# Second layer-norm statistics taken per gathered tile instead of per block

**Trace summary.** One profiled execution on the slowest core, in us unless ns is written; L12 is line 12 of the kernel. 1 busy time (PEld: TensorE's weight loads), 2 busy tenths in 40 slices (PEclk: granted clock), 3 DMA queues, 4 the chain that ended last, 5 costly groups with the idle time before them and its releaser, 6 DMA issues.

```text
span 225.1 us, 3706 instructions
## 1 busy us (share of the span) xinstructions
PE 174.8 (78%) x824; PEld 124.8 (55%) x825; DVE 165.1 (73%) x511; ACT 103.1 (46%) x271; POOL 145.3 (65%) x144
## 2 busy tenths in 40 slices
PE   0349789689798988603189999999999999999930
PEld 0233475556667548402146777777777776776720
DVE  3897999999999798799436667666777676666620
ACT  2578679596967973238023323232323232232200
POOL 1294997978888672051471777777777777777550
PEclk9999999696978898555559999999999999999985
DMA  6688669497875854032041233333332333333200
GB/s 200 200 278 297 219 202 314 125 339 206 302 245 170 253 149 140 4 113 84 24 119 51 71 96 100 106 93 102 104 95 73 107 108 95 106 94 77 73 11 0
DMA packets 20727, 31.19 MB, mean 139 GB/s; under 512 B 2558, under 2 KB 14342, under 8 KB 20712
## 3 DMA queue, kind: packets, MB, share of 16 engines
q1 hardware_dynamic: 16520, 21.27, 29.1%
q0 software_dynamic: 3744, 9.51, 14.4%
q10 hardware_dynamic: 448, 0.23, 0.4%
HBM read 22.45 MB, written 9.47 MB: 142 GB/s over the span
## 4 chain that ended last, share of the span: by engine, by line
DVE 30%; PE 25%; issue 16%; POOL 15%; DMA 6%; ACT 4%; POOLq 1%; SPq 1%; DVEq 0%; ACTq 0%
POOL shared L441 10%; PE bank L770 8%; DVE sv L884 6%; POOL out L447 5%; DVE sk L884 5%; DMA shared<-x_rows,get_id 5%; DVE six L864 4%; PE bank L790 3%; PE bank L659 3%; DVE six L922 3%; PE bank L674 2%; DVE yt L894 2%; PE bank L684 2%; PE bank L746 2%; PE bank L696 2%
## 5 line engine op out<-in xcount | busy, mean ns | idle before, releaser
L770 PE MATMUL bank<-wgu,ngt 128*128 x156 | 54.9, 476 | 0.1
L447 POOL DMA_INDIRECT out<-ob,put_id x39 | 39.8, 1021 | 18.8 <-issue 11.6
L441 POOL DMA_INDIRECT shared<-x_rows,get_id x39 | 38.1, 978 | 19.3 <-issue 9.4
L790 PE MATMUL bank<-wdn,hht 88*128 x156 | 40.1, 380 | 0.0
L1051 DVE TENSOR_SCALAR ng<-shared 128x256 f32 (+1 forms) x39 | 18.9, 484 | 20.5 <-DMA shared<-x_rows,get_id 20.2
L618 ACT ACTIVATE ngt<-bank 128x256 f32<-128x256 f32 x39 | 15.0, 384 | 41.1 <-PE bank L746 41.0
L770 PEld LDWEIGHTS bank<-wgu,ngt 128*128 128x128 f32 x156 | 27.6, 196 | 9.9 <-issue 1.9
L696 PE MATMUL bank<-kc,shared 128*128 128x128 f32 x64 | 13.5, 379 | 20.3 <-ACT shared L548 20.3
L625 ACT ACTIVATE sg<-bank 128x176 f32<-128x176 f32 x39 | 12.4, 318 | 35.0 <-PE bank L770 35.0
L790 PEld LDWEIGHTS bank<-wdn,hht 88*128 88x128 f32 x156 | 26.5, 190 | 2.4 <-issue 0.2
L1062 DVE TENSOR_TENSOR hh<-bank,sg 128x176 f32<-128x176 f32 x39 | 13.1, 335 | 16.6 <-ACT sg L625 16.4
(11 more groups left out here) (102 smaller groups left out, 299.3 us busy)
## 6 DMA issues: line engine op xcount, KB each, us to landing
x_rows<-row SPq DMA_DIRECT2D x8, 532.0 KB, 3.9
shared<-ctx_t SPq DMA_DIRECT2D x8, 512.0 KB, 5.5
shared<-x_t SPq DMA_DIRECT2D x8, 512.0 KB, 4.6
shared<-x SPq DMA_DIRECT2D x7, 512.0 KB, 3.5
wgu<-gate_up_t SPq DMA_DIRECT2D x8, 352.0 KB, 6.0
wdn<-down_t SPq DMA_DIRECT2D x8, 176.0 KB
shared<-x_rows,get_id POOLq DMA_INDIRECT x39, 2.8
out<-ob,put_id POOLq DMA_INDIRECT x39, 2.5
```

What stands on the lines that cost most here:

```text
L441: pool.indirect_dma_start(out=xg[:, n, :], out_offset=None, in_=scratch, in_offset=bass.IndirectOffsetOnAxis(ap=get_id[:, n:n + 1], axis=0 ...
L447: pool.indirect_dma_start(out=out, out_offset=bass.IndirectOffsetOnAxis(ap=put_id[:, n:n + 1], axis=0), in_=ob[n % 4][:, :], in_offset=Non ...
L770: last = nc.tensor.matmul(gu_ps[k % 2][:, 0:2 * I], ngt[k][:, g, :], wgu_flat[:, g, bass.ds(at, 2 * I)], start=(g == 0), stop=(g == G - 1))
L790: last = nc.tensor.matmul(o_ps[k % 2][:, 0:C], hht[k][:, a, :], wdn_flat[:, a, bass.ds(at, C)], start=(a == 0), stop=(a == 1))
```

**Timings so far.**

| what | value |
|---|---|
| median of three runs | 228.37 us |
| the profiled execution's own time | 227.52 us |
| its span in the trace | 225.1 us |
| PE, DVE, ACT, POOL busy, share of the span | 78%, 73%, 46%, 65% |
| 50 to 60 us (blocks): PE, DVE, ACT, POOL busy of 10 us | 8.69, 9.79, 7.80, 8.36 |
| 140 to 180 us (experts): PE, DVE, ACT, POOL busy of 40 us | 40.00, 27.31, 12.68, 30.66 |
| gather L441, scatter L447 on POOL, mean of 39 | 978 ns, 1021 ns |
| the last gather starts at | 204.17 us |
| the last scatter on POOL | 217.41 us, 0.99 us long |
| second statistics L922 and joins L929 of a block, 64.25 and 65.74 us | 1.39 us and 0.38 us |
| POOL addition 128x512, L388; POOL memset 128x8, L422 | 1269 ns; 113 ns |
| idle time on POOL between two DMA issues | 0.30 us |

**Task.**

```python
x = x + wkv(w, u, layernorm(x), ctx)          # a scan over 64 tokens of a sequence
n = layernorm(x)                              # the second normalisation
logits = n @ router_w.T
expert, weight = argmax(logits), softmax(top2(logits))[0]
x = x + weight * (silu(n @ gate[expert]) * (n @ up[expert])) @ down[expert]
```

**Change tried.** The scratch rows lose the mean and the inverse root. In the expert stage VectorE takes the moments of each gathered tile, eight tiles ahead, and joins them; the scales of the first three tiles come from ScalarE (logarithm and exponential), the others from a power on GpSimd, for one, two, two and then four tiles at a time. The gathers run 12 tiles ahead over eight semaphores, where it was seven over four. The copy of the transposed hidden values moves from VectorE to ScalarE. ScalarE's table for Silu is loaded after the first three scales.

```diff
-ROW = C + 2 + 8
-MEAN, RSTD, TOP = C, C + 1, C + 2
+ROW = C + 8
+TOP = C
+GROUP = 4
+SLOTS = 2 * GROUP
...
             def gather(n):
-                wait(pool, ng_ready[n % 4], n // 4)
+                wait(pool, six3_ready, n - SLOTS + 1)
...
+            def inverse_root(a, b, count):
+
+                pool.wait_ge(var3_ready, count)
+                nc.gpsimd.tensor_tensor(rstd3[:, a:b], var3[:, a:b], half_power[:, 0:b - a], ALU.pow)\
+                    .then_inc(rstd3_ready, 1)
...
-            LEAD = 7
+            LEAD = 12
+            pool.wait_ge(half_ready, 1)
             for n in range(LEAD):
                 gather(n)
+                if n == 6:
+                    inverse_root(3, 4, 1)
+                if n == 7:
+                    inverse_root(4, 6, 2)
+                if n == 9:
+                    inverse_root(6, 8, 3)
             for n in range(TILES):
                 if n + LEAD < TILES:
                     gather(n + LEAD)
+                g = (n + 6) // GROUP
+                if n % GROUP == 2 and g < GROUPS:
+                    a = GROUP * (g % 2)
+                    inverse_root(a, a + min(GROUP, TILES - GROUP * g), g + 2)
                 scatter(n)
...
-                if active(s, 4) and early:
-                    ln2(before4)
                 if active(s, 3):
                     evacuate(before3, 0)
-                if active(s, 4) and early:
-                    rstd2(before4)
-                if active(s, 3):
                     evacuate(before3, 1)
...
-            def step3(t, s):
+            def step3(t, s, odd, pair):
                 if live(s, 2):
                     evacuate3(ahead(t, 2))
                 if live(s, 1):
                     silu(ahead(t, 1))
-
+                evacuate_h(t)
+
+            first_rstd(0)
+            first_rstd(1)
             evacuate3((0, 0))
+            first_rstd(2)
+            nc.scalar.preload_act_table(ACT.Silu)
             evacuate3((0, 1))
             silu((0, 0))
...
                 if active(s, 4):
                     keep_logits(back(t, 4, 2))
-                    stats2(back(t, 4, 2))
...
-            stats2_half(final, 1)
-            stats2_join(final)
...
+            def moments(t, odd, pair):
+
                 i, k = t
-                wait(dve, xg_in[k], 16 * (i + 1))
+                at, n = GROUP * odd + k, 4 * i + k
+                wait(dve, xg_in[at], 16 * (pair + 1))
+                wait(dve, mv3_ready, n - SLOTS + 1)
+                vec.bn_stats(six3[:, at, :], rows_of(t)[:, 0:C]).then_inc(six3_ready, 1)
...
+            def step3(t, s, odd, pair):
...
                 if live(s, 3):
-                    normalise3(ahead(t, 3))
+                    normalise3(ahead(t, 3), odd if t[1] == 0 else 1 - odd)
                 if live(s, -2):
                     finish(back(t, 2, 4))
+                for tile, half, nth in new:
+                    moments(tile, half, nth)
                 if live(s, 1):
-                    hidden(ahead(t, 1))
-                evacuate_h(t)
+                    hidden(ahead(t, 1), new)
+                for tile, half, _ in new:
+                    join(tile, half)
...
+                if s is None or s > 3:
+                    if t[1] == 3 and live(s, 8):
+                        with_eps(GROUP * odd, GROUP * odd + GROUP, 4 * t[0] + 11, t[0] + 2)
```

More of the change, by code:

```diff
@@ L31 @@
 ROUNDS = (TILES + 3) // 4
-ROW = C + 2 + 8
-MEAN, RSTD, TOP = C, C + 1, C + 2
+ROW = C + 8
+TOP = C
+GROUP = 4
+SLOTS = 2 * GROUP
+GROUPS = (TILES + GROUP - 1) // GROUP
 PAD_ID = 2 * TOK
@@ L139, in build @@
         nmr1 = two("nmr1", [P, JT])
-        six2 = two("six2", [P, JT, 6])
-        lnv2 = two("lnv2", [P, JT])
         logit = sb("logit", [P, NT, E])
@@ L183, in four @@
             return [sb(f"{name}{k}", shape, dt) for k in range(4)]
+        six3 = sb("six3", [P, SLOTS, 6])
+        mv3 = sb("mv3", [P, SLOTS, 2])
+        var3 = sb("var3", [P, SLOTS])
+        lnv3 = sb("lnv3", [P, GROUP])
+        rstd3 = sb("rstd3", [P, SLOTS])
+        half_power = sb("half_power", [P, GROUP])
         ng = four("ng", [P, C])
@@ L209, in build @@
             "const_in", "wu_in", "rw_in", "wgu_in", "wdn_in"))
-        fills_ready, decay_ready = (sem(n) for n in ("fills_ready", "decay_ready"))
+        fills_ready, decay_ready, half_ready = (sem(n) for n in ("fills_ready", "decay_ready", "half_ready"))
         setup_v, exp_wu_ready, diag_ready, rwt_tr, rwt_ready = (sem(n) for n in (
@@ L223, in build @@
             "rows_ready", "rows_read", "logit_ready", "logit_read"))
-        six2_ready, mv2_ready, lnv2_ready, rstd2_ready = (sems(n, 2) for n in (
-            "six2_ready", "mv2_ready", "lnv2_ready", "rstd2_ready"))
         route_v, hot_ready, rank_ready, lo_ready, at_hi_ready, num_hi_ready = (sem(n) for n in (
@@ L230, in build @@
             "off_lo_ready", "off_sq_ready", "at_lo_dve", "at_lo_act", "id_ready", "table_ready", "word_ready"))
-        xg_in, ng_ready, ngt_tr, ngt_ready, gu_ready, sg_ready, hh_ready = (sems(n, 4) for n in (
-            "xg_in", "ng_ready", "ngt_tr", "ngt_ready", "gu_ready", "sg_ready", "hh_ready"))
+        xg_in = sems("xg_in", SLOTS)
+        six3_ready, mv3_ready, var3_ready, lnv3_ready, rstd3_act, rstd3_ready = (sem(n) for n in (
+            "six3_ready", "mv3_ready", "var3_ready", "lnv3_ready", "rstd3_act", "rstd3_ready"))
+        ng_ready, ngt_tr, ngt_ready, gu_ready, sg_ready, hh_ready = (sems(n, 4) for n in (
+            "ng_ready", "ngt_tr", "ngt_ready", "gu_ready", "sg_ready", "hh_ready"))
         z_ready = sems("z_ready", 4)
@@ L263, in ahead @@
             i, k = t
-            return (i, k + n) if k + n < 4 else (i + 1, k + n - 4)
+            return (i + (k + n) // 4, (k + n) % 4) if k + n >= 4 else (i, k + n)
+        ACT_TILES = 3
         def run_blocks(step, first, last):
@@ L276, in run_tiles @@
             for s in range(8):
-                step((s // 4, s % 4), s)
-            with eng.Fori(0, (whole - 3) // 2) as two_rounds:
-                for i in (two_rounds * 2 + 2, two_rounds * 2 + 3):
+                step((s // 4, s % 4), s, s // 4, 0)
+            with eng.Fori(0, (whole - 5) // 2) as two_rounds:
+                for odd, i in enumerate((two_rounds * 2 + 2, two_rounds * 2 + 3)):
                     for k in range(4):
-                        step((i, k), None)
-            for s in range(4 * (whole - 1), TILES):
-                step((s // 4, s % 4), s)
+                        step((i, k), None, odd, two_rounds + 1)
+            for s in range(4 * (whole - 3), TILES):
+                step((s // 4, s % 4), s, s // 4 % 2, s // 8)
         LO_DVE, LO_ACT = ((0, 7), (7, 14), (14, 21)), ((21, 27), (27, 32))
@@ L344, in store @@
                 i, h = t
-                wait(sp, rstd2_ready[h], i + 1)
+                wait(sp, rows_read[h], 2 * i + 2)
                 wait(sp, logit_read[h], i + 1)
@@ L439, in gather @@
             def gather(n):
-                wait(pool, ng_ready[n % 4], n // 4)
+                wait(pool, six3_ready, n - SLOTS + 1)
                 pool.indirect_dma_start(
                     out=xg[:, n, :], out_offset=None, in_=scratch,
-                    in_offset=bass.IndirectOffsetOnAxis(ap=get_id[:, n:n + 1], axis=0)).then_inc(xg_in[n % 4], 16)
+                    in_offset=bass.IndirectOffsetOnAxis(ap=get_id[:, n:n + 1], axis=0)).then_inc(xg_in[n % SLOTS], 16)
+            def inverse_root(a, b, count):
+                pool.wait_ge(var3_ready, count)
+                nc.gpsimd.tensor_tensor(rstd3[:, a:b], var3[:, a:b], half_power[:, 0:b - a], ALU.pow)\
+                    .then_inc(rstd3_ready, 1)
             def scatter(n):
@@ L474, in evacuate @@
                 nc.scalar.activation(row[h][:, 2 * q:2 * q + 2, 0:C], rows_ps, ACT.Copy).then_inc(rows_read[h], 1)
[L476 to L487, removed]
             def exp_k(t, g):
@@ L552, in step @@
             def step(t, s):
-                before, before2, before3, before4 = (back(t, n, 2) for n in range(1, 5))
+                before, before2, before3 = (back(t, n, 2) for n in range(1, 4))
                 if active(s, 2):
@@ L578, in step @@
                     normalise(t)
-                early = s < STEPS - 2
-                if active(s, 4) and early:
-                    ln2(before4)
                 if active(s, 3):
                     evacuate(before3, 0)
-                if active(s, 4) and early:
-                    rstd2(before4)
-                if active(s, 3):
                     evacuate(before3, 1)
-                if not early:
-                    ln2(before4)
-                    rstd2(before4)
             exp_wu()
@@ L597, in _ @@
             run_blocks(step, 1, STEPS)
-            nc.scalar.preload_act_table(ACT.Silu)
             act.wait_ge(at_hi_ready, 1)
@@ L627, in silu, with first_rstd, evacuate_h @@
                 nc.scalar.activation(th[k][:, :], z[k][:, :], ACT.Tanh, scale=0.5).then_inc(th_ready[k], 1)
```

(99 more changed lines are left out.)

**Predicted.** GpSimd was taken to pace the expert stage, ScalarE's loop to limit the block stage. Net +6 us in the expert stage, with savings of 0.5 and 1.1 us about +4 us, gave 232.0 us, range 225.0 to 237.0.

**After the run.** Change in run time: +4.8%.

| | before | after |
|---|---|---|
| median of four runs each | 227.87 us | 239.26 us |
| ratio, 95% interval | | 1.048 (1.039 to 1.058) |
| profiled execution's own time, and its span | 227.52, 225.1 us | 240.60, 238.7 us |
| first gather starts | 109.49 us | 109.64 us |
| last gather starts | 204.17 us | 204.50 us |

The change makes the kernel 4.8% slower, some 11 us. In these two executions everything up to the first gather takes the same time; from there to the end it is 115.6 us before (225.1 - 109.49) and 129.1 us after. Of the ten executions of the kernel without the powers, in the first experiment, one took 375.43 us; it is in the slow state and is left out of that kernel's ratio.

What follows compares the result with a forecast made beforehand.

Steps and rivals of the forecast that it cites:

- The direction: Whole kernel: slower, chance 0.60, against 0.24 for within 1% and 0.16 for faster.
- the place: Expert stage: the loss was to arise here, net +6 us, about +4 us with the two savings elsewhere.
- GpSimd set the pace: Expert stage: GpSimd's gather and scatter take 2.61 us per tile, TensorE can do one in 2.49 us.
- the power's price: Expert stage, GpSimd: 0.5 us per power with its issue, ten before the last gather, 5 us.
- GpSimd's early wait: Expert stage: the change fills this wait of 4.42 us with five more gathers.
- The tail: Expert stage, after the last gather: needed eight tiles ahead, not three, so five more tiles at 2.49 us, 12.5 us.
- The blocks: Block stage: 1.77 us per block leaves VectorE, but ScalarE's loop of 9.89 us has no slack; 0.5 us saved, no more.
- The routing saving: Routing chain: the last two statistics and their joins leave the place ahead of the table of tile numbers, 1.1 us saved.

Runs made afterwards that it cites:

- the first experiment: The changed kernel with GpSimd's powers left out, VectorE writing a straight line, 1.5 - var/2, in place of the inverse root: 226.22 us, ratio to before 0.997.

**Why the prediction was wrong in size.**

The forecast was slower, 232.0 us, in a range of 225.0 to 237.0; 239.26 us came out. The direction and the place were right, the sum was not.

**The main cause.** GpSimd was already slower per tile than TensorE: its gather and scatter take 2.61 us, TensorE's work 2.49 us. The forecast took this to mean that GpSimd set the pace before the change. The trace of before shows otherwise: the gathers run seven tiles ahead, and from the third tile up to 187.31 us TensorE's transposes stayed 2.49 us apart, but for one interval of 2.61 us. Only behind that did late rows stretch four intervals to between 2.76 and 2.91 us, 1.35 us in all. The first of them:

```profile
187.31 0.38 PE L746 MATMUL bank<-kc,ng 128*128 128x128 f32 x2
190.22 0.44 PE L746 MATMUL bank<-kc,ng 128*128 128x128 f32 x2 [0.20 <-DVE ng L1051]
```

The change gives GpSimd eleven powers, which it must run in order between its DMA issues. With them it needs 2.85 to 2.89 us per tile, and now TensorE waits in every round up to the last gather. With the powers left out and everything else of the change kept, the kernel took 226.22 us, the same as before (ratio 0.997, 0.993 to 1.001); with the powers executed into a tile that nobody reads, it took 236.74 us (ratio 1.046, 1.040 to 1.051). So 10.5 us of the loss are what the powers take of GpSimd's time, with the early waits in front of them, whether their answer is used or not. What waiting for the answer adds is not shown apart from noise: the changed kernel's own ratio is 1.048 (1.039 to 1.058), and one trace of each gives 2.3 us (129.1 against 126.8 us from the first gather to the end). The rest of the change, the statistics on VectorE and the copy on ScalarE among it, comes to 0.5 us in the same count (116.1 against 115.6).

**The step that failed: the power's price.** The prediction put a power with its issue at 0.5 us, as an estimate between a memset of 0.11 us and an addition of 128x512 at 1.27 us, and had ten of them before the last gather: 5 us. With these 5 us the last gather was to come 6 us earlier, so without powers 11 us earlier. The 11 us were right: with the powers left out the last gather started 83.6 us after the first, where it was 94.7 us before the change. With the powers it was 94.9 us, so they and their waits took 11.2 us instead of 5. The power of 128x4 took 1.05 us, as long as a whole gather. Nine powers and not ten stand ahead of the last gather: six of four columns, 6.3 us, and three early ones of one and two columns, which took 0.57, 0.81 and 0.81 us. The tenth comes right behind it, in the timeline after:

```profile
204.50 0.98 POOL L451 DMA_INDIRECT shared<-x_rows,get_id  x1 [0.30 <-issue]
205.49 1.05 POOL L458 TENSOR_TENSOR rstd<-var,half_power 128x4 f32<-128x4 f32 x1
```

**A cost left out: the wait of the early powers.** The prediction had the five additional gathers fill GpSimd's early wait of 4.42 us. But a power among those gathers waits for its variance, and GpSimd runs in order. Of the changed kernel's three early powers:

```profile
118.82 0.57 POOL L458 TENSOR_TENSOR rstd<-var,half_power 128x1 f32<-128x1 f32 x1 [0.49 <-DVE var L1067]
...
121.21 0.81 POOL L458 TENSOR_TENSOR rstd<-var,half_power 128x2 f32<-128x2 f32 x1 [0.62 <-DVE var L1067]
...
126.62 0.81 POOL L458 TENSOR_TENSOR rstd<-var,half_power 128x2 f32<-128x2 f32 x1 [2.12 <-DVE var L1067]
```

The waits of 0.49, 0.62 and 2.12 us give back 3.2 of the 4.42, and are part of the 11.2 us. The last gather, forecast near 198 us, started at 204.50.

**The tail was sized right.** Five more tiles after the last gather were forecast at 12.5 us; from the last gather to the end it took 34.2 us, where it was 20.9, so 13.3 more. But the tail costs only where the last gather does not come earlier by as much. With the powers left out the same eight tiles of lead gave a tail of 32.4 us, and the time was that of before, because the last gather then started 83.6 us after the first (94.9 us with the powers) and TensorE was busy throughout, at 2.49 us per tile.

**The blocks were right.** Taking 1.77 us per block from a VectorE that is 98% busy was forecast to bring 0.5 us, as ScalarE's loop through TensorE was just as long. That loop's period was 9.98 us after, 9.89 before, and from the first block's normalisation (7.03 us before, 7.59 after) to the last one's at 69.33 and 69.26 us it took 0.6 us less (62.30 and 61.67). This is one trace of each, and the start of the first gather differs by more than that between the traces.

**The routing saving did not come.** The 1.1 us of statistics did leave the chain between the slot numbers and the table. But from the end of the slot numbers (98.37 and 98.66 us) to the last table piece (106.66 and 106.74) it took 8.29 us before and 8.08 after. The two pieces of that table on GpSimd and the three on VectorE, before and then after (shortest, median, longest in ns):

```profile
L1025 DVE TENSOR_TENSOR at_lo<-iota_b,lo_b x3: 1078/1079/1079, 103.6 to 105.6; 128x896 bf16<-128x896 bf16 x3
L431 POOL TENSOR_TENSOR at_lo<-iota_b,lo_b x2: 1470/1969/2468, 98.4 to 99.9; 128x768 bf16<-128x768 bf16 x1, 128x640 bf16<-128x640 bf16 x1
```

```profile
L1023 DVE TENSOR_TENSOR at_lo<-iota_b,lo_b x3: 1078/1079/2134, 102.6 to 105.7; 128x896 bf16<-128x896 bf16 x3
L441 POOL TENSOR_TENSOR at_lo<-iota_b,lo_b x2: 2466/2542/2617, 98.7 to 101.3; 128x768 bf16<-128x768 bf16 x1, 128x640 bf16<-128x640 bf16 x1
```

The two engines seem to take turns at these comparisons. After the change VectorE's first comparison (start 98.58, length 1.45 us) ended at 100.03 us. GpSimd's piece of 128x768, begun at 98.74 us, ended 1.33 us behind that, VectorE's second comparison 1.32 us later, GpSimd's second piece 1.11 us later and VectorE's first piece of the table 0.94 us later. Each of these was begun while the one ahead of it ran, and each took far longer than that by the profile: 2.62, 2.61, 2.47 and 2.13 us.

```profile
98.58 1.45 DVE L1016 TENSOR_TENSOR at_hi<-iota_b,hi_b 128x1248 bf16<-128x1248 bf16 x1
98.74 5.05 POOL L441 TENSOR_TENSOR at_lo<-iota_b,lo_b 128x768 bf16<-128x768 bf16 x2 [12.41 <-DVE lo_b L1013]
...
100.07 2.61 DVE L1019 TENSOR_TENSOR num_hi<-at_hi,tile_b 128x1248 bf16<-128x1248 bf16 x1
...
102.60 4.14 DVE L1023 TENSOR_TENSOR at_lo<-iota_b,lo_b 128x896 bf16<-128x896 bf16 x3
```

Before the change the statistics ran while GpSimd did its piece of 128x768, which then took 1.47 us: they hid in GpSimd's turn, and taking them away saved almost nothing. No run isolates this; it is read from the traces.

**What to carry to other kernels.**

Ask of every engine what it does per tile against the pace of the slowest, and count idle gaps, not busy shares: GpSimd was at 77% busy in the expert stage (30.66 of 40 us) and yet had no time to give, since 0.30 us in which it shows no work lie between any two of its DMA issues. Look too at whether the engine downstream waits: GpSimd was the slower one per tile and yet cost TensorE only 1.35 us, as its lead of seven tiles lasted almost to the end. A small operation moved to an engine without slack costs its whole time in every round once the lead is used up, even where nobody reads the answer. And before paying for relief on the busiest engine, look whether a loop through another engine has the same period: here 14 us of VectorE's work (eight blocks at 1.77 us) went out of the blocks and the routing, and 0.6 us came back in the blocks.

**What the runs showed of the hardware.**

- GpSimd's power grows with its columns and is dear for its size: 0.57 us for 128x1, 0.81 us for 128x2, 0.89 us for 128x3, 1.05 us for 128x4 in the changed kernel (0.71 and 0.72 us for 128x2 where nobody read the answer). An addition of 128x512 took 1.27 us. The price of one column is more than half that of four, so four powers of one column would take 2.3 us by an estimate from these rows, where the grouped one took 1.05 us.
- An operation on GpSimd starts right behind a DMA issue, with no gap (a gather of 0.98 us at 170.01, the power at 171.01), and the issue behind it starts 0.19 to 0.20 us after it, where two issues are 0.30 us apart. A round with a power is longer by about as much as the power itself (11.39 to 11.55 us against four times 2.61 us), not by the power and a further gap.
- VectorE and GpSimd slowed each other down when both compared arrays in SBUF: VectorE's piece of 128x896 took 2.13 us where it began beside GpSimd and 1.08 us alone, and GpSimd's piece of 128x768 took 2.62 us beside VectorE's comparison and 1.47 us beside its statistics. The Trainium skill (GPSIMD Engine Reference, Specifications) says that GpSimd shares its SBUF interfaces with VectorE and that they contend when a VectorE instruction has two SBUF inputs. The traces agree: VectorE's comparisons, which have two, came with the longer time of GpSimd's piece, 2.62 us, and its statistics, which have one, with 1.47 us. The ends of these operations, 0.94 to 1.33 us apart in the rows above, look like turns taken and not like a common slowdown.
